# A graph network on one core: the third layer's message sum moved from accumulating DMAs to ranked places in memory and a sum on TensorE

### What does this kernel compute?

```python
def _L2_gnn_ref(x, i, j, rbf, Wl, bl, W0, b0, W2, b2, gamma, beta):   # i = src, j = dst
    Wxh = x @ Wl.T + bl
    m = rbf @ W0.T
    m = jax.nn.silu(m @ W0.T + b0) @ W2.T + b2
    msg = m * Wxh[j]
    agg = jax.ops.segment_sum(msg, i, num_segments=x.shape[0])
    h = x + agg
    mu = jnp.mean(h, axis=-1, keepdims=True)
    var = jnp.mean(jnp.square(h - mu), axis=-1, keepdims=True)
    return (h - mu) / jnp.sqrt(var + 1e-05) * gamma + beta
```

### Which lines change?

Each message of layer 3 is written once, without accumulation, to a place of its own in a DRAM table `cells`: 100 blocks of 128 source nodes with 384 places each, so a place is 384 x block + rank. The rank of an edge among those of its block within a span of 7 turns is made in pass 1 (`blocks_of`, `ranks_of`, `rank_of`, `carry`), which loses its histogram and its marks. A row has 130 numbers: the message, a 1 (so that the sum also gives the `src` count) and the node's number within its block plus a key of the span. There are two tables ("sides"): while one span is scattered to one, the span before is read from the other in contiguous pieces of 5 blocks (`load_cells`, 1920 rows of 520 bytes) in the 5 middle turns of a span, one piece per group. VectorE compares the 15 tiles of a piece with the node numbers (`matches`), TensorE multiplies (`cell_sums`, 15 products of 128x129), and VectorE adds to the kept rows and the counts (`add_cells`). The last span is read behind the pass. `equal2`, the copy of its result, the four tables and `add_parts` go. VectorE computes the places (`places`). Both tables are zeroed in layer 2, as the four were.

```diff
+SPANS = 7
+SPAN = ITS // SPANS
+CELL = 384
+ROWW = 130
...
+UC = 5
+UNITS2 = NB // UC
...
 
...
         ADDR = sb("ADDR", [1, GROUPS], i32)
-        NRI = sb("NRI", [1, 1], i32)
...
+            def zero_cells(i):
+
+                sp.dma_start(zero_v[ds(i, 1)].rearrange("a q (k n) -> (a q) k n", n=390),
+                             emb[64:128, 0:390].unsqueeze(1).to_broadcast([64, TRASH * ROWW // (64 * 390 * (ITS + 1)), 390]))\
+                  .then_inc(zero_out, 16)
 
...
+            def load_cells(side, u, done, cu, k):
+
+                sp.wait_ge(part_done, done)
...
+                sp.wait_ge(cell_mm, 2 * cu + 2)
+                sp.dma_start(cellb[:, k].rearrange("p (s c) w -> p s (c w)", s=UC),
+                             cells_v[ds(NB * side + UC * u, UC)].rearrange("s p w -> p s w")).then_inc(cell_in[k], 16)
+
...
+                    sp.wait_ge(rows_mm, 2 * g + 2)
+                    apart(sp)
+                    sp.dma_start(rbf_t[:, k], rbf[ds(4 * e + j, 1)].rearrange("a p n -> (a p) n")).then_inc(rbf_in[k], 16)
+                    sp.dma_start(drow[0:W, k], drow_d[ds(4 * e + j, 1), :].to_broadcast([W, GT * P])).then_inc(rbf_in[k], 16)
+                    sp.dma_start(twin[0:W, k], tabs[2][ds(start, W), :]).then_inc(rbf_in[k], 16)
+                    if side is not None:
+                        u = 4 * (i - 1) + j
+                        load_cells(side, u, (SPANS + 1) * q + h + 1, units_done(q, h) + u, k)
...
+                        if is_first and j == 1:
+                            for k in range(1, IG):
+                                pool.wait_ge(rows_out[k], 16 * GT * n + 16)
+                                apart(pool)
+                            pool.sem_inc(part_done, 1)
...
-                            if not (is_first and j == 0 and t < COPIES):
-
-                                pool.wait_ge(scat[c], 16 * (2 * (4 * n + j) + t // COPIES))
...
-                            pool.indirect_dma_start(accs[c], bass.IndirectOffsetOnAxis(IDX[:, j // 2, col:col + 1], 0),
-                                                    ring[:, j, t, :], None, compute_op=ALU.add).then_inc(scat[c], 16)
...
+                            c = GT * (j % 2) + t
+                            pool.indirect_dma_start(cells, bass.IndirectOffsetOnAxis(IDX[:, j // 2, c:c + 1], 0),
+                                                    ring2[:, j, t, :], None).then_inc(rows_out[j], 16)
...
+            def carry(n, j, h):
+
+                g = IG * n + j
+                act.wait_ge(rank_mm, g + 3)
+                total = BANK[2 * (j % 2) + 1][0:1, 4 * NB:5 * NB]
+                if h is None:
+                    nc.scalar.activation(rt, total, ACT.Copy).then_inc(rt_ok, 1)
+                else:
+                    nc.scalar.activation(totals[:, ds(NB * h, NB)], total, ACT.Copy)
+                    nc.scalar.activation(rt, total, ACT.Copy, scale=0.0).then_inc(rt_ok, 1)
...
+            def blocks_of(i, j, g):
+
+                v.wait_ge(rank_mm, g + 1)
+                v.tensor_tensor(oh0[:, j % 2], IOB[:, 0:NB].unsqueeze(1).to_broadcast([P, GT, NB]),
+                                group_tiles(src_hi, i, j).unsqueeze(2).to_broadcast([P, GT, NB]), ALU.is_equal)\
+                 .then_inc(blocks_ok, 1)
+
+            def rank_of(i, j, g):
+
+                v.wait_ge(rank_mm, g + 3)
+                v.wait_ge(rt_ok, g + 2)
+                v.wait_ge(rank_ok, g + 1)
+                for b in range(2):
+                    last = v.tensor_tensor(prod[:, 4 * b:4 * b + 4, :],
+                                           BANK[2 * (j % 2) + b][:, 0:4 * NB].rearrange("p (t n) -> p t n", n=NB),
+                                           oh0[:, j % 2, 4 * b:4 * b + 4, :], ALU.mult)
+                last.then_inc(prod_ok, 1)
+                v.wait_ge(prod_ok, g + 3)
+                v.tensor_reduce(group_tiles(ranks, i, j), prod, AX.X, ALU.add).then_inc(rank_ok, 1)
...
-                                v.wait_ge(srow0_in[j % 2], 16 * (2 * n + j // 2 + 1))
-                                for t in range(GT):
-                                    tile = GT * (4 * i + j) + t
-                                    last = v.scalar_tensor_tensor(
-                                        out=same0[:, t, :], in0=srow0[:, j % 2, P * t:P * t + P],
-                                        scalar=srcs_i[:, ds(tile, 1)], in1=beforeb,
-                                        op0=ALU.is_equal, op1=ALU.mult, accum_out=earlier[:, ds(tile, 1)])
-                                last.then_inc(same0_ok, 1)
...
-                    last = v.tensor_scalar(same[:, j % 2, t, :], srow[:, j % 2, P * t:P * t + P], srcc[:, c:c + 1], None,
-                                           ALU.is_equal)
-                last.then_inc(same_ok, 1)
-
-            with v.Fori(0, nr) as r:
...
+            def places(n, e, half):
+
+                k = 2 * n + half
+                count = [0]
+
+                def then(ins):
...
+
+                drel = DREL[:, ds(IT * e + 16 * half, 16)]
+                v.wait_ge(srcc_in[half], 32 * (n + 1))
+                v.wait_ge(idx_ok, k + 2)
+                for j in (2 * half, 2 * half + 1):
+                    v.wait_ge(rows_out[j], 16 * GT * n + 16)
+                v.tensor_scalar(block_i, srcc[:, half, :], 7, None, ALU.logical_shift_right)
+                v.tensor_scalar(low_i, srcc[:, half, :], P - 1, None, ALU.bitwise_and)
+                then(v.tensor_scalar(rank_f, rank_t[:, half, :], ROFF[:, 0:1], None, ALU.subtract))
+                v.tensor_scalar(ring2[:, 2 * half:2 * half + 2, :, FEAT + 1], low_i.rearrange("p (j t) -> p j t", t=GT),
...
+                                            op0=ALU.is_ge, op1=ALU.mult))
+                then(v.scalar_tensor_tensor(out=row_f, in0=row_f, scalar=SIDE[:, 0:1], in1=trash[:, 16 * half:16 * half + 16],
+                                            op0=ALU.add, op1=ALU.subtract))
+                then(v.scalar_tensor_tensor(out=take[:, 3], in0=drel, scalar=WEND[:, 0:1], in1=take[:, 2],
+                                            op0=ALU.is_lt, op1=ALU.mult))
+                then(v.tensor_tensor(row_f, row_f, take[:, 3], ALU.mult))
+                v.tensor_tensor(IDX[:, half, :], row_f, trash[:, 16 * half:16 * half + 16], ALU.add).then_inc(idx_ok, 1)
+
+            def matches(cu, loads, k, s):
+
+                if s == 0:
+                    v.wait_ge(cell_in[k], 16 * loads)
+                    apart(v)
+                v.wait_ge(cell_mm, 2 * cu + s + 3)
+                c0, c1 = (0, 9) if s == 0 else (9, 15)
+                v.tensor_tensor(match[s], wanted.unsqueeze(1).to_broadcast([P, c1 - c0, P]),
+                                cellb[:, k, c0:c1, FEAT + 1:FEAT + 2].to_broadcast([P, c1 - c0, P]), ALU.is_equal)\
+                 .then_inc(match_ok, 1)
+
+            def add_cells(u, cu, s):
+
+                v.wait_ge(cell_mm, 2 * cu + s + 5)
+                b0, b1 = (0, 3) if s == 0 else (3, UC)
+                found = BANK[6 + s][:, 0:(b1 - b0) * (FEAT + 1)].rearrange("p (b f) -> p b f", f=FEAT + 1)
+                at = ds(UC * u + b0, b1 - b0)
+                v.tensor_tensor(A1r[:, at, :], A1r[:, at, :], found[:, :, 0:FEAT], ALU.add)
+                v.tensor_tensor(DEG[:, 0, at], DEG[:, 0, at], found[:, :, FEAT], ALU.add).then_inc(cell_add, 1)
...
+            def ranks_of(j, g):
+
+                pe.wait_ge(blocks_ok, g + 1)
+                pe.wait_ge(prod_ok, g + 1)
+                pe.wait_ge(rt_ok, g + 1)
+                a, b, blocks = BANK[2 * (j % 2)], BANK[2 * (j % 2) + 1], oh0[:, j % 2]
+
+                def later(bank, t, lo, hi, at, start):
+                    return mm(bank[:, NB * (lo - at):NB * (hi - at)], ONES[:, :],
+                              blocks[:, t, :].unsqueeze(1).to_broadcast([P, hi - lo, NB]), start=start, stop=False)
+
+                mm(a[:, 0:4 * NB], beforeb, blocks[:, 0:4, :], start=True, stop=False)
+                for t in range(GT):
+                    if t < 3:
+                        later(a, t, t + 1, 4, 0, False)
+                    later(b, t, max(4, t + 1), 9, 4, t == 0)
+                mm(b[:, 0:4 * NB], beforeb, blocks[:, 4:8, :], start=False, stop=False)
+                mm(a[:, 0:4 * NB], one_row, rt.unsqueeze(1).to_broadcast([1, 4, NB]), start=False, stop=True)
+                mm(b[:, 0:5 * NB], one_row, rt.unsqueeze(1).to_broadcast([1, 5, NB]), start=False, stop=True).then_inc(rank_mm, 1)
...
-                for t in range(4):
-                    last = mm(BANK[6 + s][:, 128 * t:128 * t + 128], same[:, j % 2, 4 * s + t, :], msg2[:, s, t, :],
-                              start=True, stop=True)
-                last.then_inc(comb_mm, 1)
...
-                    last = mm(BANK[s % 2][:, :], ident, parts[:, s, c, :], start=(c == 0), stop=(c == COPIES - 1))
-                last.then_inc(projected, 1)
-
-            each_unit(pe, add_parts, PARTS)
+            def cell_sums(cu, k, s):
+
```

(168 more changed lines are left out.)

395 lines of the change are left out of this document (202 added, 193 removed).

### Where does the old version spend its time?

How to read it: one execution, slowest core, us unless ns; L and a number is a source line. 1 busy time by engine, 2 the same in 40 slices (tenths; PEclk the granted TensorE clock), 3 DMA queues, 4 the chain that set the end, 5 groups by cost and what they waited for, 6 DMA issues and landing times.

```text
span 12232.7 us, 142755 instructions
## 1 busy us (share of the span) xinstructions
PE 6498.6 (53%) x38266; PEld 5595.6 (46%) x38266; DVE 4712.3 (39%) x13182; ACT 1625.4 (13%) x2624; POOL 8938.4 (73%) x7852
## 2 busy tenths in 40 slices
PE   6333333368888886666656666334444434333334
PEld 3333333357777776555545555133333333333333
DVE  5566656665555554222222222423333333100102
ACT  3000000021111114222222222200000000000000
POOL 1777777757777774888888888277777775777775
PEclk9555555579999998777777777655555555555555
DMA  6222222222222224555555555511111112222222
GB/s 228 78 78 76 78 77 79 76 70 70 71 69 71 71 70 87 100 100 100 100 100 102 102 102 100 116 49 48 48 49 48 49 48 57 53 53 53 53 53 62
DMA packets 846129, 946.09 MB, mean 77 GB/s; under 512 B 283848, under 2 KB 615432, under 8 KB 845772
## 3 DMA queue, kind: packets, MB, share of 16 engines
q0 software_dynamic: 426496, 514.30, 22.1%
q1 hardware_dynamic: 419456, 430.09, 12.0%
q10 hardware_dynamic: 144, 1.32, 0.0%
HBM read 719.64 MB, written 225.41 MB: 77 GB/s over the span
## 4 chain that ended last, share of the span: by engine, by line
POOL 53%; issue 21%; DMA 11%; PE 9%; DVE 2%; SPq 1%; POOLq 1%; ACT 1%; DVEq 0%; ACTq 0%
POOL WORK L550 46%; POOL acc L515 7%; DMA acc<-WORK,IDX 7%; DMA A<-tab 2%; PE BANK L1287 2%; DMA WORK<-tab,IDX 2%; PE BANK L1409 1%; PE BANK L1401 1%; PE BANK L1419 1%; PE BANK L1459 1%; PE BANK L1430 1%; PE BANK L1262 1%; PE BANK L1263 1%; DMA tab<-WORK 1%; DMA IDX<-in_src 0%
## 5 line engine op out<-in xcount | busy, mean ns | idle before, releaser
L550 POOL DMA_INDIRECT WORK<-tab,IDX x6272 | 6403.2, 1021 | 2274.4 <-issue 2179.5
L1287 PE MATMUL BANK<-WORK 128*128 128x80 f32 x9408 | 2164.6, 425 | 3639.5 <-DMA WORK<-tab,IDX 3566.9
L1287 PEld LDWEIGHTS BANK<-WORK 128*128 128x128 f32 x9408 | 2051.2, 330 | 3755.2 <-issue 2951.1
L515 POOL DMA_INDIRECT acc<-WORK,IDX x1568 | 2469.0, 1575 | 589.8 <-issue 398.2
L920 DVE TENSOR_TENSOR A<-A,BANK 128x80 f32 x784 | 185.5, 237 | 2722.6 <-PE BANK L1287 2535.7
L1401 PE MATMUL BANK<-A,CW 128*128 128x512 f32 x784 | 502.1, 727 | 1131.4 <-DMA A<-tab 1131.4
L1361 PEld LDWEIGHTS BANK<-WORK 128*128 128x128 f32 x6272 | 789.4, 200 | 506.8 <-DVE WORK L1074 387.8
L1361 PE MATMUL BANK<-WORK 128*128 128x80 f32 x6272 | 806.3, 284 | 246.9 <-DVE WORK L1074 246.4
L1340 PE MATMUL BANK<-B2S,ONES 128*128 128x128 bf16 x3136 | 736.1, 235 | 0.0
L1409 PEld LDWEIGHTS BANK<-R,A 128*128 128x128 f32 x3136 | 595.7, 223 | 267.0 <-issue 239.5
L1145 DVE TENSOR_TENSOR A<-A,BANK 128x512 f32<-128x512 f32 x392 | 269.6, 688 | 1037.1 <-ACT A L667 1037.1
(11 more groups left out here) (162 smaller groups left out, 8464.2 us busy)
## 6 DMA issues: line engine op xcount, KB each, us to landing
WORK<-tab,IDX POOLq DMA_INDIRECT x6272, 2.5
A<-in_rbf SPq DMA_DIRECT2D x196, 512.0 KB
tab<-WORK SPq DMA_DIRECT2D x100, 512.0 KB, 2.6
WORK<-srow_d SPq DMA_DIRECT2D x196, 256.0 KB, 3.3
A<-srow_d SPq DMA_DIRECT2D x196, 256.0 KB
A<-drow_d SPq DMA_DIRECT2D x196, 160.0 KB
tab<-WORK SPq DMA_DIRECT2D x100, 256.0 KB, 2.3
acc<-WORK SPq DMA_DIRECT2D x200, 128.0 KB
```

The source lines that it names most:

```text
L515: pool.indirect_dma_start(accs[c], bass.IndirectOffsetOnAxis(IDX[:, j // 2, col:col + 1], 0), ring[:, j, t, :], None, compute_op=ALU.add). ...
L550: pool.indirect_dma_start(ring[:, j, t, :], None, tabs[p], bass.IndirectOffsetOnAxis(IDX[:, j // 2, c:c + 1], 0))\
L1287: last = mm(BANK[4 + j % 2][:, 0:W], ring[:, j, t, :], sel[:, j % 2, t, :], start=(t == 0), stop=(t == GT - 1))
```

### How fast was the old version?

| | |
|---|---|
| time, median of 3 | 12228.96 us (12220.68 to 12237.63) |
| span of the profiled execution | 12232.7 us |
| busy: GpSimd / TensorE / VectorE / ScalarE | 73% / 53% / 39% / 13% |
| chain that ended last: gathers of L550 / scatters of L515 / DMA into the tables | 46% / 7% / 7% |
| the layer 3 pass, first to last scatter | about 4740 to 7700 us |
| granted TensorE clock in that pass | 0.77 to 0.80 of full speed |

### What did the forecast say?

The prediction took GpSimd's accumulating scatters to bound layer 3's pass. Its terms, 12229 - 820 + 105 - 165, summed to 11350 us; with 50 us for untested chains it forecast 11400 us, range 11120 to 11800.

### Did it help?

The edit saved 5.7% of the run time.

The median went from 12228.49 to 11527.24 us (11523.13 to 11537.7), a ratio of 0.9427 with a 95% interval of 0.9414 to 0.9441: 701 us less. The span of the profiled execution is 11525.5 us.

The account below looks back on a forecast made before the run.

Parts of the forecast that it names:

- The main cause: Layer 3's pass: bound by GpSimd's 1056 accumulating scatters in 2000 us; plain ones take it from 2970 to 2150 us, 820 less.
- the changes of span: Layer 3's pass: going from one span of 7 turns to the next costs about 35 us.
- The floor: Layer 3's pass: a plain scatter costs GpSimd a gather's 1.253 us, 10.0 us per group in place of 15.15.
- The groups with a piece: Layer 3's pass: 140 of 196 groups take 11.3 us, from TensorE's 9.6 to 12.0 us, waits and queued loads.
- The way to the other side: Layer 3's pass: choked DMA queues make piece groups take 20 us, 1220 us more, about 12620 us; chance of slower 0.06.
- Pass 1: Gathers there fall from 11.35 to about 10.5 us per group as wide one-hots and marks go, 165 us less.
- The chain of ranks through TensorE and ScalarE: Pass 1: the risk that making the ranks holds the gathers and so prevents the 165 us saving; no separate chance.
- Zeroing: Zeroing of the tables, done in layer 2: its time was said to hardly move, like layer 4's.
- The tail: Behind layer 3's pass: reading the last span, with the statistics no longer overlapped, costs about 70 us net.
- the 50 us added as a margin: Whole kernel: 50 us added to the sum of 11350 us for the untested chains, giving 11400 us.

### Why was the prediction right, and where it was off?

**The main cause, right.** It was forecast that layer 3's pass is bound by GpSimd's work on scatters that accumulate, and that a plain scatter costs it what a gather does. The pass fell from 2970 to 2186 us (forecast 2150 and 35 for the changes of span) out of a total of 701 us saved. The cause is the accumulation alone: taken away in the kernel before, with every wait and product kept, it brought the time to 11442 us; put back in the changed kernel it brought 12348 us, above the 12228 of before. In the profile one scatter fell from 1573 to 1063 ns of GpSimd's time, which over 1568 scatters is 800 us.

**The floor, nearly right.** A plain scatter was priced by the gathers at 1.253 us with issue, 10.0 us per group. It takes 0.972 + 0.305 = 1.277 us, 10.2. With the reading back during the pass left out, a group took 2033 / 196 = 10.4 us.

**The groups with a piece: the number right, the reason wrong.** 11.3 us was given for TensorE, thought to end last with 9.6 to 12.0 us of work, and for queued loads. A group with a piece took 11.39 us and one without took 10.60 (10.2 forecast, and 35 us for the changes of span beside it). TensorE's clock did rise, from 0.78 to 0.91, and its work in a group with a piece is 10.26 us, within the forecast's bounds. The 9.63 us per group from which they start were read from a stretch that began in layer 2's pass; layer 3's pass alone has 1794 / 196 = 9.15. But the wait that ends last is GpSimd's own: its work and issue fill 11.0 of the 11.39 us. It waits for messages 11.7 us in 500, and its scatters are stretched from 972 ns to a mean of 1063, for the most part by VectorE's comparisons, instructions of 1152 or 768 numbers with both operands in SBUF. Made with one operand in SBUF and a scalar, the comparisons stretch the scatters less (992 ns), but take VectorE 3.2 us in place of 2.3 per piece, and the time rises to 11605 us: GpSimd and the chain of VectorE and TensorE are close together (by an estimate, 11.89 us per group with a piece in that run less 0.9 is 11.0 for the chain as it was). Leaving the pieces out saves 153 us of the pass. The Trainium skill, page "SBUF — State Buffer", section "Who interferes with whom", says that a VectorE instruction with two SBUF inputs contends with a GpSimd instruction that reads SBUF. By that rule, the traces agree for the comparisons, if making the descriptors of an indirect DMA counts as such an instruction, which no run here tests by itself.

**The way to the other side didn't come.** It was that 520-byte writes and 1 MB reads choke the DMA queues, so that a group with a piece takes 20 us. It took 11.39, at a DMA share of 0.56. (Its price of 1220 us was added to the forecast of 11400; on the sum itself, 11350, it gives 12570 and not 12620.)

**Pass 1: the step that failed.** 165 us were forecast, from fewer and narrower one-hots; this stage gave 36, a group fell only from 11.35 to 11.25 us. The forecast took the stretch of the gathers (1116 ns against 945 unstretched) to go by the work of the one-hots that left. But the stretch hardly shrank: summed over the pass's 1568 gathers it was 269 us before and 239 after. The wide one-hots held 218 of the 269 us, and in the new kernel 180 of the 239 us end with L953, the first step of the selection. A gather is held by an unbroken run of VectorE instructions with two SBUF operands and ends 0.82 us after the run does. The change lets L953 follow the blocks' one-hot (L986) without a pause, and in one group of four another instruction (L940) stands right before them. The timeline of the kernel after, GpSimd and VectorE:

```profile
1515.73 0.94 POOL L593 DMA_INDIRECT WORK<-tab,IDX  x1 [0.30 <-issue]
...
1516.86 0.68 DVE L940 SCALAR_TENSOR_TENSOR WORK<-WORK 64x512 f32<-64x512 f32 x1
1516.98 3.01 POOL L593 DMA_INDIRECT WORK<-tab,IDX  x1 [0.30 <-issue]
...
1517.46 0.98 DVE L986 TENSOR_TENSOR WORK<-IOB,A 128x800 bf16<-128x800 bf16 x1
...
1518.36 0.81 DVE L953 TENSOR_TENSOR WORK<-IOB,DREL 128x640 f32<-128x640 bf16 x1
...
1519.29 0.83 DVE L958 TENSOR_TENSOR WORK<-WORK,A 128x640 f32<-128x640 f32 x1
```

One gather takes 3.01 us where its neighbour takes 0.94. It ends at 1519.99, 0.82 us after L953 (1519.17) and before L958 does (1520.12): the pause of 0.12 us between those two lets it go on. In the kernel before:

```profile
1518.33 0.98 POOL L550 DMA_INDIRECT WORK<-tab,IDX  x1 [0.30 <-issue]
...
1522.06 2.10 DVE L962 TENSOR_TENSOR WORK<-IOB,A 128x1024 bf16<-128x1024 bf16 x2
1522.20 2.79 POOL L550 DMA_INDIRECT WORK<-tab,IDX  x1 [0.30 <-issue]
```

There the wide one-hots (2.1 us) and the selection were separate, and the eight marks between them left gaps of a read of the accumulator each, in which gathers took 0.98 us. Putting the ranks' product and reduction between one-hot and selection brought the mean from 1101 to 1057 ns, the stretch over the pass to 177 us and the time to 11473 us. Layer 2's first gather came 62 us earlier, half of the 129 us missed here; the rest is stretch that stays, 177 us where the forecast left about 100 (196 groups at 10.5 us in place of 10.0). The chain of ranks through TensorE and ScalarE, named as the risk, holds nothing there: GpSimd's waits for TensorE were 6.4 us in 1000.

**Zeroing was said to hardly move.** Layer 2's pass took 39 us more. Each gather of layer 2 rose from 950 to 975 ns; with the zeroing moved behind the pass they were 952 again. The added time is again VectorE's: the stretch of this pass's gathers was 10 us before, 47 after and 13 with the zeroing moved, and nearly all of the 47 us are in gathers that end 0.82 us after a VectorE instruction (L1150, L953, L1141, L1148), as here:

```profile
3436.03 0.56 DVE L1141 TENSOR_TENSOR WORK<-WORK 128x384 f32<-128x384 f32 x1 [1.05 <-DMA WORK<-tab,IDX]
3436.11 1.30 POOL L593 DMA_INDIRECT WORK<-tab,IDX  x1 [0.30 <-issue]
```

So the zeroing DMAs go with another meeting of gathers and VectorE's instructions. How they bring it about isn't shown.

**The tail was nearly right**: 70 us forecast, 87 measured. The last span's sum ends 151 us after the last scatter (100 for the four tables before), and the statistics that overlapped with it now follow. The 35 us for the changes of span can't be told apart in the pass; the longest pauses of GpSimd in it are two of 3.7 and 3.8 us.

The sum: 129 us missed in pass 1's stage (165 forecast, 36 measured), 38 in layer 2, 2 in layer 3's pass and 17 in the tail, less the 50 us added as a margin and 13 us in layer 4, make 123 of the 127 us between 11400 and 11527; the rest is the profiled executions' distance from the medians.

### What carries over to other kernels?

Price a DMA that GpSimd issues by what the engine itself does per instruction before looking at waits or bytes: here the accumulate flag was worth 0.58 us of engine time per scatter, and the same work as an ordinary write plus a sum on TensorE, 160 MB of extra reading included, was cheaper. Then look at VectorE's order: here instructions with two operands in SBUF held GpSimd's indirect DMAs for as long as they followed one another without a pause, so put something between them that doesn't hold, such as here the products that read PSUM or the reduction. One operand in SBUF isn't enough by itself: a comparison with a scalar (L1212) held scatters too. When less work of this kind leaves the stretch unchanged, compare the runs, not the totals.

### What did the runs show of the hardware that was not expected?

- An indirect scatter of 128 rows takes GpSimd 1553 ns with accumulation and 972 without, at the median; in the new structure the means are 1613 ns with the accumulation and 1063 without.
- A held gather ended 0.82 us after the end of the VectorE instruction that held it, and a held scatter of the changed kernel 0.84 us, in nine of ten cases within 0.01 us. A pause of 0.12 us between two such instructions was enough for a gather to go on.
- L1212, a `tensor_scalar` with one operand in SBUF (80x1024, int16 to f32, 0.74 us), held scatters up to 1.47 us; 34 of the 142 us of stretch in layer 3's pass end with it.
- Within one kernel, gathers were not stretched by VectorE's products that read PSUM or by its reduction of 800 numbers (L1001, 0.99 us): the gathers beside them at 1500.12 and 1501.37 us took 0.95 us each, and from 300 to 2450 us the 174 gathers that began under the products and the 161 under the reduction took 946 ns on average. The Trainium skill, page "SBUF — State Buffer", section "Who interferes with whom", lists `tensor_reduce` as never contending on this chip; by that rule, the trace agrees.
- DMAs issued by SP that only write a DRAM table (zeroing by 780 KB at a time, 14 MB more than before over the same pass, at 76 in place of 70 GB/s) went with gathers longer by 25 ns each and a TensorE clock of 0.87 in place of 0.94 at the same busy time. The 26 MB before, by 128 KB at a time, went with neither.
- The 520-byte scatters and the pieces of about 1 MB moved 177 GB/s at a DMA share of 0.56, less than the 0.59 of the accumulating pass at 100 GB/s.
